# ACT's copy of the next item's scores, taken in front of an item's exponent in the last sequence's stage

## The chip, the cores and the metric

The kernel runs on one core of a Trainium2 chip. The metric is the time of one execution in microseconds (us). A core has five engines that this text names as the profile does: PE (TensorE, matmuls; its weight loads are PEld), DVE (VectorE), ACT (ScalarE), POOL (GpSimd) and SP (SyncE, which issues DMAs). Each engine works through its own list of instructions in order; they meet through semaphores.

## What is computed

A tower of five parts over 4 sequences of 746 frames with 128 channels: a convolution front end, attention with a mask, a memory of 16384 rows found by product keys, attention over the 16 largest scores, and a mixture of 8 experts of which two count for each row. The change lies in the fourth part:

```python
# x: (n, m, c) = (4, 746, 128); h = 8 heads of d = 16; topk = 16; scale = c ** -0.5
qkv = x @ w_qkv + b_qkv
logit = jnp.einsum('bmd,bld->bml', qd * scale, kd)
_, idx = lax.top_k(logit, topk)
k_sel = jax.vmap(lambda kk, ii: kk[ii])(k, idx)
v_sel = jax.vmap(lambda vv, ii: vv[ii])(v, idx)
aw = jnp.einsum('bmd,bmkd->bmk', q * scale, k_sel)
aw = jax.nn.softmax(aw, axis=-1)
out = jnp.einsum('bmk,bmkd->bmd', aw, v_sel)
```

The kernel does not gather. For one head and 125 rows it computes all 746 scores, and takes the exponent of all of them and of those that are not among the 16 largest; the difference is what the softmax keeps.

## The kernel before

Rows are cut into tiles of 125, six to a sequence, 24 in all. An item is one head of one tile, so the fourth part has 192 items, numbered from 0; a tile is 8 items in a row. Items 0 to 143 (the first three sequences) run among the work of the memory. Items 144 to 191, the last sequence, have a stage of their own, in which the engines do little else. D_ITEMS is 144 and ITEMS1 is 192.

There is no scheduler: each engine's program is written out by hand as Python loops, and its instructions run in that order. An item n of this stage passes through these hands:

- PE, `tick1`: the scores of item n + 2 (L522 for 512 columns and L528 for the other 234), then the transposes of item n - 1 (L546), then the product with the values of item n - 2 (L564). The scores go into two sets of PSUM banks in turn, and s_ready is raised by each of the two matmuls. Behind `tick1` stand pieces that belong to finished tiles or to the experts' gates: L574, L582 and L591 (a tile's output), L493 and L817 (turning x and the router's logits), L835 (spreading a gate's weights, `gates`). All of these take PSUM bank 5 (BANK_X), and wait until the one who used it last has freed it.
- ACT, `copy_scores(n)` (L959): waits for both matmuls, copies the 746 scores from PSUM to `s1[n % 2]` in SBUF, and raises s_here.
- DVE, `top16_alone(n)`: waits for s_here in `scores_read` (L1322), finds the 8 largest (L1362), writes the negated largest to `negmax` and raises s_max (L1363), replaces these 8 (L1365), finds the next 8 (L1366) and replaces those (L1367), which raises s_rest. What is left is `w_rest[n % 4]`. Then `item_end` may do pieces for finished tiles: divide (L1374, L1375), addition into h_tok (L1383), statistics and normalisation (L1286 to L1300), router (L1725 and on).
- ACT, `exp_all_alone(n)` (L976): waits for s_max, takes the exponent of all scores into `pr[n % 3]`. `exp_rest(n)` (L982): waits for s_rest, takes the exponent of `w_rest`, and raises both_exp.
- POOL (L1863): subtracts the second from the first and raises p_ready.
- PE transposes the difference; ACT, `move(1, n)` (L993), copies the transposed piece out of PSUM; PE multiplies it with the values.

Between L976 and L993 of an item ACT may have `between_items` and `gates`: `finish_copy` (L999, waits for o_ready, the last product of a tile), `finish_back` (L1005), the root of a variance (L936), a copy of x (L942), the exponent of the router (L1179), and `gates` (L1185), which copies the spread weights out of bank 5 and frees it.

The semaphore e_ready is raised in the first three sequences by `exp_all` and lowered by DVE; at item 144 it is zero again.

Of the kernel before, what the change touches and what calls it, by code (L numbers as in the profile page):

```python
# [38 lines left out]
SCALE1 = C ** -0.5  # L39
# [23 lines left out]
def audio_tower(nc, t):  # L63

    with ExitStack() as ctx:
        def sb(name, shape, dt=F32):
            return ctx.enter_context(nc.sbuf_tensor(name, shape, dt))

        def sem(name):
            return ctx.enter_context(nc.semaphore(name))  # L70
# [32 lines left out]
        negmax = sb("negmax", [ROWS, 4])  # L103
# [27 lines left out]
        def col(name, i=0):  # L131
            return cols[:, COL[name] + i:COL[name] + i + 1]
# [15 lines left out]
        def s1_banks(n):  # L148
            return BANK_Y if alone(n) and n % 2 else 0
# [41 lines left out]
        e_ready = sem("e_ready")  # L191
# [160 lines left out]
        def ticks0(k):  # L352
            if k < K_TILE1:
                return range(SOLO + k - K_FIRST, SOLO + k - K_FIRST + 1)
            if k == K_TILE1:
                return TICKS_TILE1

            j, n, total = k - C_STEPS.start, len(C_STEPS), columns0_until(TICKS0 + 1)
            return range(*(next(i for i in range(TICKS_TILE1.stop, TICKS0 + 2) if columns0_until(i) * n >= total * part)
                           for part in (j, j + 1))) if j < n else range(0)  # L360
# [15 lines left out]
        ITEMS1, D_ITEMS = TILES * B, TILES * (B - 1)  # L376
# [33 lines left out]
        def gating(n):  # L410
            return [GATES[n - D_ITEMS]] if n - D_ITEMS in GATES else []
# [512 lines left out]
        def _(act):  # L924
# [30 lines left out]
            def copy_scores(n):  # L955
                act.wait_ge(s_ready, 2)
                act.sem_inc(s_ready, -2)
                at_s = 512 * s1_banks(n)
                act.copy(s1[n % 2][:, 0:T_REAL], psum[0:ROWS, at_s:at_s + T_REAL]).then_inc(s_here, 1)  # L959
# [13 lines left out]
            def exp_all_alone(n):  # L973
                act.wait_ge(s_max, 1)
                act.sem_inc(s_max, -1)
                act.activation(pr[n % 3][:, 0:T_REAL], s1[n % 2][:, 0:T_REAL], ACT.Exp,  # L976
                               bias=negmax[:, n % 3:n % 3 + 1], scale=SCALE1)

            def exp_rest(n):
                act.wait_ge(s_rest, 1)  # L980
                act.sem_inc(s_rest, -1)
                act.activation(w_rest[n % 4], w_rest[n % 4], ACT.Exp,  # L982
                               bias=negmax[:, n % 3:n % 3 + 1], scale=SCALE1).then_inc(both_exp, 1)

            def move(layer, n):
                act.wait_ge(t_ready, 1)
                act.sem_inc(t_ready, -1)
                if layer == 0:
                    w = ROWS * chunks0[n // H % TPB]
                    act.copy(pt[n % 2][:, 0:w], bank[BANK_PT][0:ROWS, 0:w]).then_inc(pt_ready, 1)  # L990
                else:
                    two = psum[0:ROWS, 512 * BANK_PT:512 * (BANK_PT + 2)].rearrange("p (a n) -> p a n", a=2)
                    act.copy(pt[n % 2].rearrange("p (a n) -> p a n", a=2),  # L993
                             two[:, :, 0:375]).then_inc(pt_ready, 1)
# [131 lines left out]
            for j in range(2 * B):  # L1126
# [5 lines left out]
                               bias=col("tok_b")).then_inc(y_relu, 1)  # L1132
# [48 lines left out]
            def gates(b, i, f, bk):  # L1181
                begin, end = ((0, GROUP), (GROUP, T_PAD))[f]
                act.wait_ge(gate_here, 1)
                act.sem_inc(gate_here, -1)
                act.copy(gate[:, i, T_PAD * b + begin:T_PAD * b + end],  # L1185
                         bank[bk][:, 0:end - begin]).then_inc(bank_free[bk], 1)

            def between_items(n, fin, second):
                for _ in at1(n, "copy"):
                    finish_copy(o_sb1)  # L1190
                for _ in at1(n, "move"):
                    finish_back(fin)
                for b in preparing(n, "root"):
                    root(TPB * b, TPB * (b + 1))
                for f, bk in ((0, BANK_X), (1, second)):
                    for b in preparing(n, "copy", f):
                        copy_part(xT[:, T_PAD * b:T_PAD * (b + 1)], f, bk)
                for b in preparing(n, "exp"):
                    gate_exp()

            for k in range(K_FIRST, K_END):
                early, n = ticks0(k), k - A1_AT
# [32 lines left out]
            for n in range(D_ITEMS, ITEMS1 + 2):  # L1235
                if D_ITEMS < n <= ITEMS1:
                    exp_rest(n - 1)
                if n < ITEMS1:
                    exp_all_alone(n)
                    between_items(n, BANK_X, BANK_X)  # L1240
                    for b, i, f in gating(n - 2):
                        gates(b, i, f, BANK_X)
                if D_ITEMS < n:
                    move(1, n - 2)
                if n + 1 < ITEMS1:
                    copy_scores(n + 1)
            finish_copy(o_sb1)

# [15 lines left out]
            for g in range(GROUPS):  # L1264
                for m in range(FCH):
# [3 lines left out]
                                   bias=col("b1", m)).then_inc(g_ready, 1)  # L1269
# [661 lines left out]
```

## Time and profile before

| | us |
|---|---|
| median of 3 runs | 2911.78 |
| lowest, highest | 2910.76, 2917.47 |
| the profiled execution | 2903.54 |
| its span, first to last instruction | 2901.7 |

| engine | busy in the span, us | share |
|---|---|---|
| PE | 2159.3 | 74% |
| DVE | 2114.8 | 73% |
| POOL | 1819.3 | 63% |
| ACT | 1588.0 | 55% |

The page of the profile gives busy time by engine and by line, and the idle time just before an instruction with what ended it. Where the releaser is written "DVEq L1322", the engine's own queue stood at a wait in line 1322. Shares over the whole span mix stages with different limits, so a stage has to be read by its own stretch. A row of the timeline has the start, the duration, the engine, the line, the operation, what it writes and reads by the program's names, how many instructions were merged, and in brackets the idle time before it. Merged matmuls such as "x2" are one product in two passes. "att" holds `s1`, `pr` and `pt`, "stage" holds `w_rest`.

### The profile page before, as it was taken

To read this page: it belongs to the slowest core of one execution; us is meant where nothing else is said; L and a number is where in the kernel's file an instruction comes from. 1 tells how busy PE (TensorE), PEld (TensorE's weight loads), DVE (VectorE), ACT (ScalarE), POOL (GpSimd) and SP (SyncE) were. 2 spreads that over 40 slices of the span, in tenths; PEclk is the share of its full clock that TensorE was granted. 3 is DMA by queue.
4 is the path that set the end of the run, shared out by engine and by line. 5 is a ranking of instruction groups with operands and counts; after the bars stand their busy time and mean duration, and the time that the engine had idled before them with its cause. 6 is when DMAs were issued, how large, how long until landed. Compare 5 with 4: busy or idle time off the path is not lost. (4 is left out here: it accounts for less than half of the span.)

```text
span 2901.7 us, 46519 instructions
## 1 busy us (share of the span) xinstructions
PE 2159.3 (74%) x11968; PEld 1443.1 (50%) x11968; DVE 2114.8 (73%) x8381; ACT 1588.0 (55%) x3472; POOL 1819.3 (63%) x1780
## 2 busy tenths in 40 slices
PE   4667778776776677767678876766666777789998
PEld 2444545554455555545555554545445455544443
DVE  3354555544689888878889897888876787867776
ACT  2245444553555565646556664655555566756665
POOL 0165657766677777777777777677773122356776
PEclk8688778887878898879888887888887887899999
DMA  3032323333333333333333333333331100000000
GB/s 69 21 100 77 90 80 100 108 88 92 94 98 105 106 103 104 102 99 101 103 102 102 104 104 98 91 103 105 103 104 56 60 3 3 1 1 4 8 4 8
DMA packets 91899, 217.92 MB, mean 75 GB/s; under 512 B 37664, under 2 KB 40891, under 8 KB 91397
## 3 DMA queue, kind: packets, MB, share of 16 engines
q0 software_dynamic: 73728, 201.42, 24.0%
q1 hardware_dynamic: 17503, 13.49, 1.9%
q8 instruction: 102, 1.67, 0.2%
q14 instruction: 144, 1.18, 0.1%
q10 hardware_dynamic: 422, 0.16, 0.0%
HBM read 210.35 MB, written 1.53 MB: 73 GB/s over the span
## 5 line engine op out<-in xcount | busy, mean ns | idle before, releaser
L1853 POOL DMA_INDIRECT arena<-in_tables,idx x1536 | 1502.1, 978 | 711.1 <-issue 452.8
L1103 ACT ACTIVATE arena<-arena,vals 125x128 f32<-125x128 f32 x1536 | 462.8, 390 | 9.3 <-ACTq L1099 4.9
L722 PE MATMUL psum<-arena,ident 125*125 125x128 f32 (+1 forms) x2624 | 379.7, 304 | 2.0 <-PEq L719 2.0
L1568 DVE CUSTOM_DVE_ANT_0 arena<-arena,xn 125x128 f32<-125x128 f32 x1536 | 340.6, 287 | 41.7 <-DMA arena<-in_tables,idx 38.3
L722 PEld LDWEIGHTS psum<-arena,ident 125*125 125x125 f32 x2624 | 344.6, 196 | 40.1 <-issue 22.8
L546 PEld LDWEIGHTS psum<-ident,att 125*125 125x125 f32 x1560 | 267.7, 232 | 187.8 <-issue 180.8
L522 PE MATMUL psum<-QK,q_slot 128*125 128x512 f32 x384 | 264.9, 779 | 108.4 <-PEq L521 108.4
L970 ACT ACTIVATE att<-att,negmax 125x746 f32<-125x746 f32 x144 | 131.7, 915 | 367.2 <-ACTq L969 367.0
L546 PE MATMUL psum<-ident,att 125*125 125x125 f32 x1560 | 285.5, 321 | 54.8 <-PEq L540 52.5
L564 PE MATMUL psum<-att,v_b 125*17 125x125 f32 x3120 | 275.0, 303 | 47.6 <-PEq L559 47.6
L1869 POOL TENSOR_TENSOR att<-att 128x500 f32<-128x500 f32 x192 | 238.3, 1245 | 110.8 <-POOLq L1868 110.1
L1828 DVE TENSOR_TENSOR att<-psum,arena 128x1000 f32<-128x1000 f32 x192 | 229.0, 1199 | 101.1 <-DVEq L1827 100.1
L1268 ACT ACTIVATE att<-att,cols 128x1000 f32<-128x1000 f32 x192 | 215.8, 1128 | 115.7 <-ACTq L1267 115.5
L1316 DVE CUSTOM_DVE_ANT_0 att<-psum,stage 125x375 f32<-125x375 f32 (+3 forms) x144 | 75.6, 526 | 254.6 <-DVEq L1313 248.6
L528 PE MATMUL psum<-QK,q_slot 128*125 128x234 f32 x384 | 140.1, 452 | 155.4 <-PEq L527 153.4
L1863 POOL TENSOR_TENSOR att<-att,stage 125x746 f32<-125x746 f32 x48 | 78.7, 1640 | 252.2 <-POOLq L1861 252.2
L564 PEld LDWEIGHTS psum<-att,v_b 125*17 125x17 f32 x3120 | 153.3, 105 | 142.2 <-issue 115.3
L906 PE MATMUL psum<-att,arena 128*128 128x500 f32 x384 | 194.2, 587 | 11.4 <-PEq L905 11.3
L891 PE MATMUL psum<-xT,arena 128*128 128x500 f32 x384 | 192.7, 585 | 0.0
L952 ACT ACTIVATE att<-att,negmax 125x375 f32<-125x375 f32 (+3 forms) x144 | 84.6, 588 | 192.9 <-ACTq L951 192.5
L965 ACT COPY att<-psum 125x512 f32<-125x512 f32 (+1 forms) x288 | 134.9, 469 | 91.0 <-ACTq L964 88.7
L1354 DVE SCALAR_TENSOR_TENSOR att<-att 125x250 f32<-125x250 f32 (+1 forms) x432 | 159.8, 413 | 32.5 <-DVEq L1350 32.0
(199 smaller groups left out, 3605.5 us busy)
## 6 DMA issues: line engine op xcount, KB each, us to landing
arena<-in_tables,idx POOLq DMA_INDIRECT x1536
q_slot<-QK SPq DMA_DIRECT2D x336, 7.8 KB
arena<-in_W SPq DMA_DIRECT2D x2, 2048.0 KB, 10.0
arena<-in_x SPq DMA_DIRECT2D x5, 186.5 KB
stage<-in_mask SPq DMA_DIRECT2D x1, 793.5 KB
q_slot<-qk_late SPq DMA_DIRECT2D x48, 7.8 KB
pkwq<-in_pkwq SPq DMA_DIRECT2D x1, 512.0 KB, 13.8
pkkeys<-in_pkkeys SPq DMA_DIRECT2D x1, 512.0 KB, 14.1
```

The lines of the kernel that those rows point to most:

```text
L522: pe.matmul(bank[s1_banks(n)][0:ROWS, :], lhsT, KT[:, 0:512], start=True, stop=True).then_inc(s_ready, 1)
L546: ins = pe.transpose(dst, pr[n % 3][:, ROWS * c:ROWS * (c + 1)], ident[0:ROWS, 0:ROWS])
L564: ins = pe.matmul(bank[BANK_O][row:row + VW, column:column + ROWS], v_n[:, h, c, :], pt[n % 2][:, ROWS * c:ROWS * (c + 1)], start=(c < 2), ...
L722: ins = pe.matmul(sum_bank[:, 0:C * w], ident[0:ROWS, 0:ROWS], G[0:ROWS, c, r:r + w, C:2 * C] if w > 1 else G[0:ROWS, c, r, C:2 * C], star ...
L891: pe.matmul(bank[m % FF_RING][:, 0:GROUP], w1[:, m, :], xT[:, g * GROUP:(g + 1) * GROUP], start=True, stop=True).then_inc(z_ready, 1)
L906: pe.matmul(y_bank[g % 2][:, 0:GROUP], w2[:, m, :], g_sum[m % FF_RING], start=(m == 0), stop=(m == FCH - 1)).then_inc(chunk_done, 1)
L1103: ins = act.activation(up, up, ACT.Copy, scale=vals[:, k:k + 1])
L1268: act.activation(zg[m % FF_RING], zg[m % FF_RING], ACT.Gelu, bias=col("b1", m)).then_inc(g_ready, 1)
L1568: ins = dve.tensor_tensor_reduce(down, down, xn2[:, g % 3, :], 1.0, 0.0, ALU.mult, ALU.add, xdot[:, k:k + 1])
L1828: dve.tensor_tensor(zg[m % FF_RING], bank[m % FF_RING][:, 0:GROUP].unsqueeze(1).to_broadcast([C, 2, GROUP]), gate[:, :, g * GROUP:(g + 1) ...
L1853: pool.indirect_dma_start(out=G[:, c, r, :], out_offset=None, in_=t["tables"], in_offset=bass.IndirectOffsetOnAxis(ap=idx[p][:, k:k + 1], ...
L1869: pool.tensor_tensor(g_sum[m % FF_RING], zg[m % FF_RING][:, 0, :], zg[m % FF_RING][:, 1, :], ALU.add).then_inc(gs_ready, 1)
```

## The change

ACT's loop over the items of the last sequence takes the copy of item n + 1 behind `exp_rest(n - 1)` and in front of `exp_all_alone(n)`; before, it stood at the end, behind `move(1, n - 2)`. For n = 144 it stays at the end. The copy for item n + 1 overwrites the buffer that the exponent of item n - 1 reads, so a wait stands in front of it that this exponent is done; `exp_all_alone` raises e_ready for it.

```diff
@@ -974,7 +974,7 @@
                 act.wait_ge(s_max, 1)
                 act.sem_inc(s_max, -1)
                 act.activation(pr[n % 3][:, 0:T_REAL], s1[n % 2][:, 0:T_REAL], ACT.Exp,
-                               bias=negmax[:, n % 3:n % 3 + 1], scale=SCALE1)
+                               bias=negmax[:, n % 3:n % 3 + 1], scale=SCALE1).then_inc(e_ready, 1)
 
             def exp_rest(n):
                 act.wait_ge(s_rest, 1)
@@ -1235,6 +1235,9 @@
             for n in range(D_ITEMS, ITEMS1 + 2):
                 if D_ITEMS < n <= ITEMS1:
                     exp_rest(n - 1)
+                if D_ITEMS < n and n + 1 < ITEMS1:
+                    act.wait_ge(e_ready, n - D_ITEMS)
+                    copy_scores(n + 1)
                 if n < ITEMS1:
                     exp_all_alone(n)
                     between_items(n, BANK_X, BANK_X)
@@ -1242,7 +1245,7 @@
                         gates(b, i, f, BANK_X)
                 if D_ITEMS < n:
                     move(1, n - 2)
-                if n + 1 < ITEMS1:
+                if n == D_ITEMS:
                     copy_scores(n + 1)
             finish_copy(o_sb1)
```

On ACT around item 154, from the exponent of the rest of item 153 (L982) on, with the end of tile 18 (L999), the root of a variance (L936) and a gate (L1185). Before:

```order
L982 ACTIVATE stage<-stage,negmax 125x746
L976 ACTIVATE att<-att,negmax 125x746
L999 COPY stage<-psum 128x500
L936 ACT_TABLE_LOAD
L936 ACTIVATE std<-std 125x6
L1185 COPY arena<-psum 128x250
L993 COPY att<-psum 125x750
L959 COPY att<-psum 125x746
L982 ACT_TABLE_LOAD
```

Now:

```order
L982 ACTIVATE stage<-stage,negmax 125x746
L959 COPY att<-psum 125x746
L976 ACTIVATE att<-att,negmax 125x746
L999 COPY stage<-psum 128x500
L936 ACT_TABLE_LOAD
L936 ACTIVATE std<-std 125x6
L1185 COPY arena<-psum 128x250
L993 COPY att<-psum 125x750
L982 ACT_TABLE_LOAD
```

The copy of item 155's scores (L959) has moved past five pieces: the exponent of item 154, the tile's copy, the root with its table load, the gate's copy and L993.

On ACT around item 170, from the exponent of the rest of item 169 on, with a tile's copy (L999), a gate (L1185) and, an item later, the router's exponent (L1179). Before:

```order
L982 ACTIVATE stage<-stage,negmax 125x746
L976 ACTIVATE att<-att,negmax 125x746
L999 COPY stage<-psum 128x500
L1185 COPY arena<-psum 128x500
L993 COPY att<-psum 125x750
L959 COPY att<-psum 125x746
L982 ACTIVATE stage<-stage,negmax 125x746
L976 ACTIVATE att<-att,negmax 125x746
L1179 ACTIVATE lg<-lg 125x48
L1185 COPY arena<-psum 128x250
```

Now:

```order
L982 ACTIVATE stage<-stage,negmax 125x746
L959 COPY att<-psum 125x746
L976 ACTIVATE att<-att,negmax 125x746
L999 COPY stage<-psum 128x500
L1185 COPY arena<-psum 128x500
L993 COPY att<-psum 125x750
L982 ACTIVATE stage<-stage,negmax 125x746
L959 COPY att<-psum 125x746
L976 ACTIVATE att<-att,negmax 125x746
L1179 ACTIVATE lg<-lg 125x48
```

Here the copies of items 171 and 172 have moved, each in front of an exponent. The lists of the other engines are as before.

## Rows read from the trace of the kernel before

**Rows 1.** Busy time by stretch: start:end, length, then each engine, granted PE clock, DMA

```profile
2294.00:2541.60 247.60, 191.04 (x1214) 133.55 (x1210) 199.77 (x389) 164.56 (x220) 76.94 (x47) 0.84 0.05 18
2541.60:2901.70 360.10, 341.18 (x891) 158.30 (x890) 247.02 (x245) 227.95 (x210) 240.07 (x193) 0.98 0.02 5
```

**Rows 2.** Groups by line in the last sequence's stage: busy, mean ns, idle before

```profile
L1362 DVE MAX8 m<-att 125x8 f32<-125x746 f32 x48 | 44.9, 935 | 25.4 <-DVEq L1322 25.0 <-issue 0.2
...
L982 ACT ACTIVATE stage<-stage,negmax 125x746 f32<-125x746 f32 x48 | 44.2, 920 | 25.1 <-ACTq L981 25.0
L976 ACT ACTIVATE att<-att,negmax 125x746 f32<-125x746 f32 x48 | 44.0, 917 | 38.8 <-ACTq L975 38.8
L993 ACT COPY att<-psum 125x750 f32<-125x750 f32 x50 | 38.8, 776 | 13.1 <-ACTq L987 13.1
L959 ACT COPY att<-psum 125x746 f32<-125x746 f32 x48 | 37.7, 786 | 1.0 <-ACTq L957 1.0
```

**Rows 3.** DVE's first pass: items 144, 146 to 148, 154 to 156, 160, 170 to 172, 179

```profile
2294.02 0.94 DVE L1362 MAX8 m<-att 125x8 f32<-125x746 f32 x1 [1.79 <-DVEq L1322]
...
2302.59 0.93 DVE L1362 MAX8 m<-att 125x8 f32<-125x746 f32 x1
2307.86 0.94 DVE L1362 MAX8 m<-att 125x8 f32<-125x746 f32 x1 [0.90 <-DVEq L1322]
2312.40 0.94 DVE L1362 MAX8 m<-att 125x8 f32<-125x746 f32 x1 [0.16 <-DVEq L1322]
...
2343.63 0.94 DVE L1362 MAX8 m<-att 125x8 f32<-125x746 f32 x1
2352.32 0.94 DVE L1362 MAX8 m<-att 125x8 f32<-125x746 f32 x1 [4.31 <-DVEq L1322]
2360.10 0.92 DVE L1362 MAX8 m<-att 125x8 f32<-125x746 f32 x1
...
2379.43 0.94 DVE L1362 MAX8 m<-att 125x8 f32<-125x746 f32 x1 [0.44 <-DVEq L1322]
...
2427.46 0.94 DVE L1362 MAX8 m<-att 125x8 f32<-125x746 f32 x1 [0.53 <-DVEq L1322]
2436.82 0.94 DVE L1362 MAX8 m<-att 125x8 f32<-125x746 f32 x1 [4.99 <-DVEq L1322]
2441.45 0.94 DVE L1362 MAX8 m<-att 125x8 f32<-125x746 f32 x1 [0.26 <-DVEq L1322]
...
2480.62 0.94 DVE L1362 MAX8 m<-att 125x8 f32<-125x746 f32 x1 [2.16 <-DVEq L1322]
```

**Rows 4.** ACT in the timeline at items 146, 154 and 170

```profile
2302.80 0.92 ACT L982 ACTIVATE stage<-stage,negmax 125x746 f32<-125x746 f32 x1 [0.86 <-ACTq L981]
2303.95 0.92 ACT L976 ACTIVATE att<-att,negmax 125x746 f32<-125x746 f32 x1 [0.23 <-ACTq L975]
...
2345.00 0.92 ACT L976 ACTIVATE att<-att,negmax 125x746 f32<-125x746 f32 x1 [0.31 <-ACTq L975]
2348.04 0.58 ACT L999 COPY stage<-psum 128x500 f32<-128x500 f32 x1 [2.12 <-ACTq L998]
...
2351.28 0.80 ACT L959 COPY att<-psum 125x746 f32<-125x746 f32 x1
...
2433.71 0.58 ACT L999 COPY stage<-psum 128x500 f32<-128x500 f32 x1 [3.97 <-ACTq L998]
```

**Rows 5.** PE in the timeline: scores of items 148, 155, 156, 171 and 172

```profile
2309.09 0.83 PE L528 MATMUL psum<-QK,q_slot 128*125 128x234 f32 x2
...
2342.16 1.19 PE L835 MATMUL psum<-ident,p_i 125*128 125x125 f32 x4 [4.38 <-PEq L485]
...
2344.85 0.98 PE L528 MATMUL psum<-QK,q_slot 128*125 128x234 f32 x2
...
2347.03 0.88 PE L564 MATMUL psum<-att,v_b 125*17 125x125 f32 x12
...
2354.19 0.56 PE L528 MATMUL psum<-QK,q_slot 128*125 128x234 f32 x2
...
2430.76 0.98 PE L528 MATMUL psum<-QK,q_slot 128*125 128x234 f32 x2
...
2437.52 0.99 PE L528 MATMUL psum<-QK,q_slot 128*125 128x234 f32 x2
```

**Rows 6.** Busy time by stretch around item 155's scores; the granted clock stands behind POOL

```profile
2343.00:2346.00 3.00, 3.00 (x8) 1.84 (x8) 2.71 (x6) 2.23 (x3) 1.13 (x1) 0.50 0.00 0
```

## The prediction

> **What bounds the kernel now.** The profile's chain of waits that ended last holds one closing instruction only, so it is no help; the argument goes by stretches. First the table by stretches [rows 1]: from 2294.0 us to 2541.6 us, 247.6 us long, runs the last sequence's stage, with DVE busy 199.8 us (81%), ACT 164.6 us, TensorE 191.0 us; behind it stand 360.1 us of the expert layers, in which nothing of the change runs. Whatever the stage gains or loses moves the rest of the program as a whole: the copies in question end with item 191, and the experts start only when its output has been made.
>
> Second, the groups by line [rows 2]. In this stage DVE finds the 16 largest scores of one item after another (48 items, 144 to 191), four passes of some 0.93 us each. Its first pass (L1362) stood idle for 25.4 us, 25.0 of it at the wait for the copied scores (L1322), in 26 waits. ACT has time to spare: its four instructions of an item take 0.92, 0.92, 0.79 and 0.78 us, and it waited 38.8 us ahead of L976 alone. So DVE bounds the stage, and what stops it is the copy L959, which stands last in an item's work on ACT.
>
> Third, the starts of L1362 in time [rows 3]. Undisturbed, DVE takes 4.29 us an item (two items in 2302.59 - 2294.02 = 8.57 us). Item 147 starts 5.27 us behind item 146, item 148 4.54 us behind that, item 155 8.69 us behind item 154, item 171 9.36 us behind item 170, item 172 another 4.63 us on, item 179 waits 2.16 us. These are the terms.
>
> **How much of the 25.0 us the copy's place is to blame for.** 1.79 us belong to item 144, whose copy does not move. After a divide or the router DVE shows 0.53 or 0.54 us at the same line although the copy had long ended, since it first runs its own settling waits: six times, of which one is shown; after an addition into h_tok 0.44 us, five times, one of them free of any copy wait [rows 3]. So 25.0 - 1.8 - 6 x 0.54 - 5 x 0.44 = 17.8 us stay. Where DVE does not wait, its next pass starts some 0.08 us before the last one's end; 15 waits break this overlap, which makes 1.2 us. One wait of 0.2 us is labelled as issue, and three of 0.05 are not listed. Together **19.4 us** is the most that the move can bring.
>
> **What is moved.** The instructions on all engines are the same, and the order on DVE, TensorE, GpSimd and SyncE too, so no DMA and no queue of them changes place. On ACT, L959 for item n+1 goes from behind L993 to in front of L976 of item n. One wait on e_ready is added in each of 46 items, for the exponent of the item before. What is queued behind it is all of ACT's item. That exponent ended some 2 us earlier (it starts 1.36 us after DVE's first pass of its item and takes 0.92 us [rows 3, 4], and the L982 ahead of the new wait comes only after DVE's 4.29 us), so nothing is waited for. The trace has no such wait alone; the nearest row is the 0.23 us that L976 shows for a wait, a decrement and their latency, so between 0 and 46 x 0.23 = 10.6 us of ACT's time, hidden in its idle 25.1 and 38.8 us [rows 2]. I take it as nothing, and as a part of the 0.36 us below if that cover were gone.
>
> In the usual item DVE's first pass starts at 2302.59. L982 starts at 2302.80, the copy would follow at 2303.63 and be over by 2304.4, where it now ends only after L993 at the close of the item; DVE next wants it at 2306.88. Its price: L976 starts at about 2304.3 instead of 2303.95 [rows 4], so 0.36 us later, and so do all copies behind it that TensorE waits for.
>
> **What is late next: TensorE's scores.** The copy for n+1 now stands behind L982 of n-1 and needs both score matmuls (L522, L528), in front of which TensorE often waits for ACT: to get back bank 5, which ACT's gate copies (L1185) free. I add 0.13 us from a matmul's end to ACT's start (L564 ends at 2347.91, L999 starts at 2348.04 [rows 4, 5]) and 0.24 us from the copy's end to DVE's start (L959 ends at 2352.08, DVE starts at 2352.32 [rows 3, 4]). With the copy's 0.79 us the first pass can start 1.16 us behind the end of L528. The places:
>
> - Item 148: L528 ends at 2309.92 [rows 5]; the gate copy that freed its bank comes 0.36 us later, so 2310.28 + 1.16 = 2311.44. DVE alone would be there at 2302.59 + 2 x 4.29 = 2311.17. Lost: 0.27 of the 1.23 us.
> - Item 155: L528 ends at 2345.83, DVE could start at 2346.99; its own pace gives 2343.63 + 4.29 = 2347.92. The whole 4.40 us is won. The exponent of item 154 runs at about 2346.7 instead of 2345.00, still ahead of the L999 at 2348.04, which waits for TensorE's values; therefore neither TensorE nor the table load behind L999 comes later.
> - Item 156: L528 ends at 2354.75, so 2355.91. DVE: 2347.92 + 7.78 (a normalisation lies between, the old distance from 2352.32 to 2360.10) = 2355.70. Lost: 0.21.
> - Items 171 and 172: L528 ends at 2431.74, so item 171 starts at 2432.90 instead of 2436.82. L999 at 2433.71 keeps its time. The next L528 ends at 2438.51, so item 172 starts at 2439.67 instead of 2441.45, where DVE's own pace would have had 2437.19. Of 5.41 us (9.36 + 4.63 - 2 x 4.29) only 1.78 are won, **3.63 lost**: TensorE waits there for a gate copy behind L999, and L999 for TensorE.
> - Item 180, behind the wait of 2.16 us at item 179: the pattern of 148 and 156 again, 0.4 us lost as an estimate from these two and the 0.36 us.
>
> All the other small waits (1.6 us at items 162 and 163, 0.3 to 0.8 us at the tiles' ends) fall away: there L528 ends over 1.16 us before DVE is ready. Sum: 19.4 - 0.27 - 0.21 - 3.63 - 0.4 = 14.9, say **15 us**.
>
> TensorE's clock bears on the largest loss. After an idle 4.38 us [rows 5] it had a granted clock of 0.50, the lower level of 1.2 GHz, from 2343 to 2346 us [rows 6], and L528 took 0.98 instead of 0.56 us [rows 5]; item 172's stood at 0.99 too. I keep that price, since TensorE's waits ahead of it stay. The Trainium skill, page TensorE: Matmul & The Clock Gate, section HAM oscillation, says that idle gaps bring the array back to the half rate; by it, a TensorE that no longer idles at item 170 would finish item 172's scores faster, by the rows some 1.2 us, and the gain would be 16 us.
>
> A rule speaks against the move. An instruction that waits on ACT holds all that stands behind it, also what is ready: L999 stood 2.12 us and held L959 for item 155, whose scores had been there since 2345.83 [rows 4, 5]. The same will hold for L976 behind a waiting copy. The Trainium skill states it on the same page, section Architectural detail: ACT's and DVE's queues are strictly first in, first out; by it alone the waits would only change owner, which is the second rival below.
>
> **The rivals.** *All of it is won* (19.4 us): if TensorE is earlier at item 172 too. Against it stands the circle of L999 and the gate copy. 2911.78 - 19.4 = 2892.4 us.
> *TensorE's scores take over* (half the gain, some 7 us): the delayed exponents (item 147's would start at about 2311.1, behind the copy that starts at 2310.41, when 2302.59 + 4.29 + 1.36 = 2308.24 would do) delay GpSimd's subtraction, the transposes and the bank copies so that the next items wait too. For it: four of my places already lose something. Against it: after each of them ACT has 4.29 us for 3.0 us of work and is back within two items. It gives 2911.8 - 7 = 2905 us.
> *Slower*: the ring from L976 over L993 and TensorE back to ACT is the real bound, and each item pays the 0.36 us that the exponent comes later: 47 x 0.36 = 17 us, 2928.7 us. It decides if ACT's wait ahead of L976 is not slack; at 38.8 us in 47 waits it is.
> *Nothing moves*: if DVE's waits at L1322 were not the copy's. In the rows each long one ends 0.24 us behind an L959, so this is hardly open.
>
> **How the numbers follow.** The profiled execution took 2903.54 us (span 2901.7 and 1.8 around it), so it would be 2888.5 us after; the median of the runs shown lies 8.2 us higher, at 2911.78 (2910.76 to 2917.47), and I set the forecast against it: 2911.8 - 15 = **2897 us**. Chances: the forecast 0.60, all won 0.14, half the gain 0.20, nothing or slower 0.06. The range runs from 2889 us (all won, and some of the spread towards the profiled execution) to 2906 us (half the gain). A measurement of this kernel can tell some 0.3%, or 8.7 us, from no change: faster by more 0.78, within 0.19, slower 0.03.
>
> **What would show it.** L1362's idle time falls from 25.4 to some 12 us: 1.8 + 5.4 of its own overheads, and under 5 of waits. Item 155 starts 4.3 us behind item 154. The longest wait left is item 172's, 2 to 3 us, then item 171's, about 1.1. L976 waits less often for s_max and L959 waits now for TensorE. The stage lasts 232 to 233 us, and the part behind it still 360. It would be wrong if L1362 still had over 15 us, or if the part behind grew.

## The result, and the profile after

| | before | after |
|---|---|---|
| median of 8 runs, us | 2911.27 (2905.31 to 2922.45) | 2893.43 (2888.90 to 2900.63) |
| ratio, 95% interval | | 0.9936 (0.9922 to 0.9950) |
| the profiled execution, us | 2903.54 | 2890.46 |
| its span, us | 2901.7 | 2888.7 |

The kernel became 17.8 us faster, 0.64%; the forecast was 15 us and 2897 us. The changed kernel was timed twice more, beside other runs of the one before: 2902.5 against 2914.88 us, ratio 0.9956 (0.9939 to 0.9972), and 2896.52 against 2914.31 us, ratio 0.9939 (0.9920 to 0.9959). So 12 to 18 us.

The two profiled executions differ by 13.0 us of span only, and by more in the stage. In the changed kernel's profile all lines behind 1237 have moved by three: DVE's first pass is L1365, its wait L1325. In the kernels of the experiments they move by a few more. Busy time by stretch, with the columns of [rows 1]; the first stretch runs from item 144's first pass to item 191's, the second begins at the end of item 191:

```profile
2300.80:2524.40 223.60, 176.34 (x1195) 123.51 (x1190) 194.34 (x382) 158.48 (x217) 75.17 (x46) 0.90 0.05 20
2528.50:2888.70 360.20, 340.53 (x893) 158.05 (x892) 247.25 (x246) 227.93 (x210) 240.15 (x193) 0.98 0.02 5
```

The part behind is as long as in [rows 1], 360 us. From the first start of the first pass to its last there are 2524.38 - 2300.81 = 223.57 us; before there were 243.14. The stage won 19.6 us. But it began 6.8 us later than in the trace of before, though nothing ahead of it was changed: 19.6 - 6.8 = 12.8, plus 0.2 us behind the stage, is the 13.0 us. DVE is now busy 87% of the stretch; before, between the same two starts, it was 81%.

Groups by line in the stage after, which answer to [rows 2]:

```profile
L982 ACT ACTIVATE stage<-stage,negmax 125x746 f32<-125x746 f32 x48 | 44.3, 922 | 25.0 <-ACTq L981 25.0
L976 ACT ACTIVATE att<-att,negmax 125x746 f32<-125x746 f32 x48 | 44.1, 919 | 6.7 <-ACTq L975 6.6
L993 ACT COPY att<-psum 125x750 f32<-125x750 f32 x50 | 39.0, 781 | 5.9 <-ACTq L987 5.9
L959 ACT COPY att<-psum 125x746 f32<-125x746 f32 x48 | 37.2, 775 | 32.3 <-issue 16.4 <-ACTq L957 15.9
```

```profile
L1365 DVE MAX8 m<-att 125x8 f32<-125x746 f32 x48 | 44.7, 931 | 8.6 <-DVEq L1325 8.5
```

DVE's idle time ahead of its first pass went from 25.4 to 8.6 us, of which 3.1 us belong to item 144. The rest are the 0.54 and 0.44 us that it shows after its own pieces, which never were the copy's. ACT's waiting changed its owner: it no longer waits for the maximum (L975, 38.8 to 6.7 us) but for TensorE's scores ahead of the copy (1.0 to 32.3 us). Half of that is labelled "issue", but of the 14 copies with this label 13 start 0.11 or 0.12 us behind the end of their L528, as those labelled as a wait do. The starts of the first pass, for items 144, 146 to 148, 154 to 156 and 170 to 172, answer to [rows 3]:

```profile
2300.81 0.94 DVE L1365 MAX8 m<-att 125x8 f32<-125x746 f32 x1 [3.10 <-DVEq L1325]
...
2309.38 0.93 DVE L1365 MAX8 m<-att 125x8 f32<-125x746 f32 x1
2313.66 0.93 DVE L1365 MAX8 m<-att 125x8 f32<-125x746 f32 x1
2318.05 0.94 DVE L1365 MAX8 m<-att 125x8 f32<-125x746 f32 x1
...
2348.44 0.93 DVE L1365 MAX8 m<-att 125x8 f32<-125x746 f32 x1
2352.72 0.93 DVE L1365 MAX8 m<-att 125x8 f32<-125x746 f32 x1
2360.44 0.92 DVE L1365 MAX8 m<-att 125x8 f32<-125x746 f32 x1
...
2425.34 0.94 DVE L1365 MAX8 m<-att 125x8 f32<-125x746 f32 x1 [0.54 <-DVEq L1325]
2429.64 0.93 DVE L1365 MAX8 m<-att 125x8 f32<-125x746 f32 x1
2433.91 0.93 DVE L1365 MAX8 m<-att 125x8 f32<-125x746 f32 x1
```

Item 155 follows 154 in 4.28 us (8.69 before), item 171 follows 170 in 4.30 (9.36), item 172 follows in 4.27 (4.63). In this execution DVE loses at the wait for the copy only 0.1 us at item 148 and 0.1 at item 164. ACT at items 145 and 170, which answers to [rows 4]:

```profile
2305.31 0.92 ACT L982 ACTIVATE stage<-stage,negmax 125x746 f32<-125x746 f32 x1 [1.55 <-ACTq L981]
2306.13 0.76 ACT L959 COPY att<-psum 125x746 f32<-125x746 f32 x1
2306.79 0.92 ACT L976 ACTIVATE att<-att,negmax 125x746 f32<-125x746 f32 x1
...
2427.60 0.78 ACT L959 COPY att<-psum 125x746 f32<-125x746 f32 x1 [2.22 <-ACTq L957]
2428.28 0.92 ACT L976 ACTIVATE att<-att,negmax 125x746 f32<-125x746 f32 x1
```

The copy follows L982 after 0.82 us, without a gap for the added wait, and the exponent of item 145 starts 1.69 us behind DVE's first pass (2305.10), 0.33 us later than the 1.36 of before. At item 170 the copy waited 2.22 us for TensorE and the exponent started 2.94 us behind the first pass, 1.58 us later than before, and DVE lost nothing there. TensorE around the gate's matmuls (L835) of item 168, and before them the scores of item 168; the two behind are item 171's, and answer to [rows 5]:

```profile
2411.07 2.07 PE L522 MATMUL psum<-QK,q_slot 128*125 128x512 f32 x2
...
2425.11 1.13 PE L835 MATMUL psum<-ident,p_i 125*128 125x125 f32 x8 [1.63 <-PEq L485]
2426.07 1.02 PE L522 MATMUL psum<-QK,q_slot 128*125 128x512 f32 x2
2426.93 0.56 PE L528 MATMUL psum<-QK,q_slot 128*125 128x234 f32 x2
```

In the trace of before, the same matmuls of the gate, and the first of item 172's scores:

```profile
2427.22 2.04 PE L835 MATMUL psum<-ident,p_i 125*128 125x125 f32 x8 [3.47 <-PEq L485]
...
2435.88 1.85 PE L522 MATMUL psum<-QK,q_slot 128*125 128x512 f32 x2
```

The granted clock stands behind POOL, as in [rows 6]: before, from 2427 us, and after, from 2425 us.

```profile
2427.00:2431.00 4.00, 3.78 (x11) 2.77 (x12) 3.10 (x7) 1.41 (x2) 1.50 (x1) 0.50 0.01 4
2425.00:2429.00 4.00, 3.79 (x30) 2.91 (x30) 3.22 (x7) 1.78 (x3) 1.51 (x1) 1.00 0.00 0
```

Item 171's scores took 1.02 and 0.56 us; before, the second of them took 0.98 [rows 5]. This is where the prediction missed, and what the experiments are about.

### The profile page after: what moved, and what is told of

It reads as the page before. It is cut to its first block and busy times, and to the rows that moved or that the text cites. A ratio compares the mean times of both kernels' runs of the same rounds, so it can differ in the third digit from the quotient of the medians.

```text
span 2888.7 us, 46519 instructions
## 1 busy us (share of the span) xinstructions
PE 2169.3 (75%) x11968; PEld 1454.5 (50%) x11968; DVE 2113.6 (73%) x8381; ACT 1584.8 (55%) x3472; POOL 1819.7 (63%) x1780
## 5 line engine op out<-in xcount | busy, mean ns | idle before, releaser
L722 PE MATMUL psum<-arena,ident 125*125 125x128 f32 (+1 forms) x2624 | 392.4, 311 | 1.9 <-PEq L719 1.9
L722 PEld LDWEIGHTS psum<-arena,ident 125*125 125x125 f32 x2624 | 357.8, 203 | 40.5 <-issue 23.7
L1571 DVE CUSTOM_DVE_ANT_0 arena<-arena,xn 125x128 f32<-125x128 f32 x1536 | 340.5, 286 | 42.2 <-DMA arena<-in_tables,idx 38.8
L522 PE MATMUL psum<-QK,q_slot 128*125 128x512 f32 x384 | 253.2, 747 | 101.0 <-PEq L521 101.0
L528 PE MATMUL psum<-QK,q_slot 128*125 128x234 f32 x384 | 142.4, 458 | 152.6 <-PEq L527 151.2
```

Source lines behind the costliest of these rows:

```text
L522: pe.matmul(bank[s1_banks(n)][0:ROWS, :], lhsT, KT[:, 0:512], start=True, stop=True).then_inc(s_ready, 1)
L722: ins = pe.matmul(sum_bank[:, 0:C * w], ident[0:ROWS, 0:ROWS], G[0:ROWS, c, r:r + w, C:2 * C] if w > 1 else G[0:ROWS, c, r, C:2 * C], star ...
L1571: ins = dve.tensor_tensor_reduce(down, down, xn2[:, g % 3, :], 1.0, 0.0, ALU.mult, ALU.add, xdot[:, k:k + 1])
```

## The experiments

All are read by the same measure: the start of item 144's first pass, and the time from there to item 191's. Each row is one profiled execution. The changed kernel has three of them; the kernel before has one, and the wait alone, whose copies all stand where they stood before, gives its stage a second time, 243.13 against 243.14 us.

| kernel | item 144 starts, us | the stage, us | the part behind, us | median, us |
|---|---|---|---|---|
| before | 2294.02 | 243.14 | 364.5 | 2911.27 |
| after | 2300.81 | 223.57 | 364.3 | 2893.43 |
| after, once more | 2303.88 | 227.24 | 364.3 | 2902.5 |
| after, a third time | 2306.09 | 227.03 | 361.6 | 2896.52 |
| only items 171 and 172 | 2305.74 | 241.36 | 364.1 | |
| the same with repeated products | 2304.54 | 237.81 | 364.5 | |
| copy behind the exponent | 2309.70 | 224.26 | 361.5 | 2896.89 |
| the wait alone | 2289.31 | 243.13 | 364.6 | |
| before, with repeated products | 2301.44 | 235.52 | 365.4 | |
| after, with repeated products | 2297.39 | 223.60 | 365.4 | 2892.29 |
| the copy done twice | 2293.91 | 232.75 | 361.5 | |
| behind the exponent, with repeated products | 2306.87 | 223.64 | 363.9 | 2891.81 |

### The changed kernel once more

No edit.

> The changed kernel once more. The last sequence's stage is measured from the first to the last start of DVE's first pass (items 144 and 191): 243.14 us before, 223.57 us after. In the two profiles item 144 started at 2294.02 us before and at 2300.81 us after, though nothing ahead of it was changed. Theory A (that start wanders from run to run and the stage does not): the stage lasts 223.6 us within 0.5, and item 144 starts at another time than 2300.8 us, anywhere from 2290 to 2305 us. Theory B (the change itself makes the part ahead some 7 us longer): item 144 starts at 2300.8 us again, within 1 us.

Theory A holds for the start, 2303.88 us, but not for the stage: it lasted 227.24 us, 3.7 more than the first time. The starts of items 169 to 172:

```profile
2424.21 0.93 DVE L1365 MAX8 m<-att 125x8 f32<-125x746 f32 x1
2429.57 0.94 DVE L1365 MAX8 m<-att 125x8 f32<-125x746 f32 x1 [0.54 <-DVEq L1325]
2434.93 0.94 DVE L1365 MAX8 m<-att 125x8 f32<-125x746 f32 x1 [0.99 <-DVEq L1325]
2440.09 0.94 DVE L1365 MAX8 m<-att 125x8 f32<-125x746 f32 x1 [0.78 <-DVEq L1325]
```

Items 171 and 172 come 5.36 and 5.16 us behind the item ahead, 1.1 and 0.9 us over DVE's own pace; items 156, 164 and 180 lost another 0.4, 1.0 and 0.4. TensorE at the same place, with item 168's scores first:

```profile
2414.66 1.12 PE L522 MATMUL psum<-QK,q_slot 128*125 128x512 f32 x2
...
2429.33 2.04 PE L835 MATMUL psum<-ident,p_i 125*128 125x125 f32 x8 [4.53 <-PEq L485]
2431.17 1.91 PE L522 MATMUL psum<-QK,q_slot 128*125 128x512 f32 x2
2432.88 0.93 PE L528 MATMUL psum<-QK,q_slot 128*125 128x234 f32 x2
```

The same program, and the other way round: item 168's scores were fast here (1.12 us against 2.07), TensorE reached the gate's wait early and idled 4.53 us instead of 1.63, and came out of it with matmuls of twice the length. What the copy waits for thus depends on where TensorE's clock is low, and that differs between executions of one program. In all twelve profiles L835 began 0.23 or 0.24 us ahead of item 170's first pass: the end of this wait keeps its place against DVE, so a TensorE that comes earlier only idles longer.

### Only the copies of items 171 and 172

```diff
-                if D_ITEMS < n and n + 1 < ITEMS1:
+                moved = n in (170, 171)
+                if moved and D_ITEMS < n and n + 1 < ITEMS1:
                     act.wait_ge(e_ready, n - D_ITEMS)
                     copy_scores(n + 1)
...
-                if n == D_ITEMS:
+                if (n == D_ITEMS or not moved) and n + 1 < ITEMS1:
                     copy_scores(n + 1)
```

> Only the copies of items 171 and 172 are moved; all others stand where they stood before. Theory A (the prediction's working for this place holds for its premise, a TensorE that comes to the gate's matmuls of item 168 after 3.5 us of idleness and at the lower clock; in the whole change that premise was gone): of 5.41 us 1.8 are won, item 172 starts 12.2 us behind item 170, the stage lasts 241.4 us, L522 and L528 of item 171 take 1.9 and 0.98 us. Theory B (the working was wrong in itself, whatever the clock): all 5.4 us are won, item 172 starts 8.6 us behind item 170, the stage lasts 237.7 us.

Items 170 to 172, and TensorE from the gate's matmuls on:

```profile
2441.79 0.94 DVE L1366 MAX8 m<-att 125x8 f32<-125x746 f32 x1 [0.54 <-DVEq L1326]
2446.73 0.94 DVE L1366 MAX8 m<-att 125x8 f32<-125x746 f32 x1 [0.56 <-DVEq L1326]
2451.91 0.94 DVE L1366 MAX8 m<-att 125x8 f32<-125x746 f32 x1 [0.81 <-DVEq L1326]
```

```profile
2441.55 1.90 PE L835 MATMUL psum<-ident,p_i 125*128 125x125 f32 x8 [2.89 <-PEq L485]
2443.25 1.91 PE L522 MATMUL psum<-QK,q_slot 128*125 128x512 f32 x2
...
2449.36 1.02 PE L522 MATMUL psum<-QK,q_slot 128*125 128x512 f32 x2
```

Item 172 started 10.12 us behind item 170, between the two theories (12.2 and 8.6). Item 171's scores were slow, as A has it, but item 172's ran at the full rate, which in the trace of before they did not. So 1.6 us were lost instead of 3.6. The idle time ahead of item 172's gate matmuls does not tell the two apart: it was 1.84 us here and 1.78 before. The stage's 241.36 us agree with A's 241.4 by chance: 3.9 us were won here; at items which this kernel leaves alone, 1.9 more than before were lost at item 163, 0.3 at item 155 and 0.4 at item 168, and 0.7 less at item 176.

### The same, with TensorE kept at work

```diff
                 tick1(n, K_END)
+                for _ in range(2 if n == 168 else 0):
+                    values(1, n - 2, False)
```

> As the kernel with only the copies of items 171 and 172 moved; beside that TensorE repeats the product with the values of item 166 (12 matmuls, 0.82 us) twice where it would idle for 3.5 us ahead of the gate's matmuls of item 168. Theory A (the clock is what cost 3.6 us at item 172): the matmuls behind run at the higher clock, L522 and L528 of item 171 take 1.02 and 0.56 us, item 172 starts 8.6 to 9.6 us behind item 170, the stage lasts 237.7 to 238.7 us. Theory B (the clock does not matter, the order of the waits does): as without the repetition.

```profile
2433.94 2.10 PE L564 MATMUL psum<-att,v_b 125*17 125x125 f32 x36
2437.89 1.13 PE L835 MATMUL psum<-ident,p_i 125*128 125x125 f32 x8 [1.84 <-PEq L485]
2438.85 1.02 PE L522 MATMUL psum<-QK,q_slot 128*125 128x512 f32 x2
```

```profile
2438.13 0.94 DVE L1368 MAX8 m<-att 125x8 f32<-125x746 f32 x1 [0.54 <-DVEq L1328]
2442.42 0.93 DVE L1368 MAX8 m<-att 125x8 f32<-125x746 f32 x1
2446.70 0.93 DVE L1368 MAX8 m<-att 125x8 f32<-125x746 f32 x1
```

With 24 needless matmuls in the gap, L835 took 1.13 us instead of 1.90 and L522 1.02 instead of 1.91, and item 172 started 8.57 us behind item 170, DVE's own pace. Theory A: the clock costs what is lost at items 171 and 172. The circle of waits is still there and just has room: in the changed kernel's first profile item 172's L528 ended at 2432.67 us, so that by the prediction's 1.16 us DVE could have started at 2433.83, and it started at 2433.91. This is one execution, but all four kernels with repeated products at this place had item 171's scores at 1.02 and 0.56 us, and in six of the eight profiles without them its L522 took 1.81 to 1.91 us.

### The kernel before, with TensorE kept at work

The same repetition in the kernel before, behind items 152, 160, 168 and 176, with no copy moved.

> The kernel before, unmoved, in which TensorE repeats a product with values (12 matmuls, 0.82 us) twice behind tick1 of items 152, 160, 168 and 176, where it would idle for 2 to 4.5 us. Theory A (a part of DVE's waits of before, 4.4 us at item 155 and 5.1 us at item 171, is TensorE's lower clock): item 155 starts 6.5 to 7.8 us behind item 154 instead of 8.69, item 171 starts 6.9 to 7.7 us behind item 170 instead of 9.36, the stage lasts 238 to 240 us. Theory B (they come from the copy's place alone): the stage lasts 243 us.

```profile
2432.53 0.94 DVE L1364 MAX8 m<-att 125x8 f32<-125x746 f32 x1 [0.54 <-DVEq L1324]
2439.33 0.94 DVE L1364 MAX8 m<-att 125x8 f32<-125x746 f32 x1 [2.42 <-DVEq L1324]
2443.62 0.93 DVE L1364 MAX8 m<-att 125x8 f32<-125x746 f32 x1
```

```profile
2432.30 1.12 PE L835 MATMUL psum<-ident,p_i 125*128 125x125 f32 x8 [2.19 <-PEq L485]
2433.26 1.02 PE L522 MATMUL psum<-QK,q_slot 128*125 128x512 f32 x2
```

The stage fell from 243.14 to 235.52 us, more than theory A had asked for. Item 155 came 6.45 us behind item 154 (8.69), item 171 6.80 us behind item 170 (9.36), item 172 4.29 behind that (4.63), item 179 5.07 us behind 178 (6.54). These are 6.6 of the 7.6 us; another 0.7 is item 184's, ahead of which nothing is repeated. So of the 19.6 us that the move won in the first trace, some 6.6 to 7.6 were also to be had from the clock without it, by one profile of each.

### The changed kernel, with TensorE kept at work

The same repetition in the changed kernel.

> The changed kernel with the same repeated products. Its stage lasted 223.57 us in one execution and 227.24 us in another, with losses at items 156, 164, 171, 172 and 180. Theory A (these losses are items whose scores TensorE makes at the lower clock): none of them is over 0.5 us, the stage lasts 223.4 to 224.0 us. Theory B (they are of another origin): the stage lies between 223.6 and 227.3 us as before, with 0.9 us or more lost at item 164, 171 or 172. In the whole time 0 to 4 us are too little to be told.

The stage lasted 223.60 us; items 164, 171, 172 and 180 came at DVE's pace, and the one wait for the copy left was 0.36 us at item 148, where nothing is repeated ahead of it. Theory A. The ratio was 0.9929 (0.9908 to 0.9950), which can't be told from the changed kernel's.

### The wait alone

```diff
                 if D_ITEMS < n and n + 1 < ITEMS1:
                     act.wait_ge(e_ready, n - D_ITEMS)
-                    copy_scores(n + 1)
...
-                if n == D_ITEMS:
+                if n + 1 < ITEMS1:
                     copy_scores(n + 1)
```

> The wait on e_ready and the count that the exponent raises are added, and the copy stays where it stood before. Theory A (the wait is met some 2 us before it is reached and costs nothing): the stage lasts 243.1 us as before, within 0.5 us, and up to 2 us more where TensorE's clock is low at other items than in the trace of before. Theory B (each such wait holds ACT for some 0.1 to 0.2 us, and DVE waits for ACT's copy at some 19 items): 2 to 4 us longer at those items.

The stage lasted 243.13 us, and the waits of before are back at their places (4.33 us at item 155, 5.01 at item 171). ACT's group of L976 there:

```profile
L976 ACT ACTIVATE att<-att,negmax 125x746 f32<-125x746 f32 x48 | 44.0, 918 | 38.4 <-ACTq L975 29.0 <-issue 9.4
```

9.4 us of its idle time now have another label, 0.2 us for each of the 46 items, but the sum is 38.4 us as against 38.8 [rows 2]: what the wait costs is hidden in a wait that is there anyway. Theory A. This run took 2898.82 us in all, 4.7 us less than the profiled execution of before, and item 144 had started 4.7 us earlier, at 2289.31 us; the whole time of one execution says nothing about this change.

### The copy behind the exponent

```diff
-                if D_ITEMS < n and n + 1 < ITEMS1:
-                    act.wait_ge(e_ready, n - D_ITEMS)
-                    copy_scores(n + 1)
                 if n < ITEMS1:
                     exp_all_alone(n)
+                    if D_ITEMS < n and n + 1 < ITEMS1:
+                        act.wait_ge(e_ready, n - D_ITEMS)
+                        copy_scores(n + 1)
                     between_items(n, BANK_X, BANK_X)
```

> The copy of item n + 1 stands behind the exponent of item n and in front of the pieces between, with the wait on e_ready; so the exponent comes no later than before. Theory A (what matters is only that the copy no longer stands behind the pieces and L993): the stage lasts 223.6 us within 1, as with the whole change. Theory B (the exponent that comes 0.36 us later is what keeps TensorE busy up to its waits, and so its clock high): TensorE falls to the lower clock at item 170 again, and 1 to 4 us are lost at items 171 and 172.

224.26 us, with 0.7 us lost at item 148 and 0.3 at item 156, none at 171 and 172. Theory A, as far as one profile goes: it is enough that the copy comes ahead of the pieces between and of L993. The ratio was 0.9937 (0.9919 to 0.9954), the changed kernel's within the noise. That the order never brings the lower clock back is not shown: TensorE stayed at the higher one here, as it did in one of three profiles of the changed kernel.

### The copy done twice

```diff
                     act.wait_ge(e_ready, n - D_ITEMS)
+                    act.wait_ge(s_ready, 2)
+                    at_s = 512 * s1_banks(n + 1)
+                    act.copy(T(1)[:, 0:T_REAL], psum[0:ROWS, at_s:at_s + T_REAL]).then_inc(act_self, 1)
                     copy_scores(n + 1)
+                    act.wait_ge(act_self, 1)
+                    act.sem_inc(act_self, -1)
```

> The changed kernel in which ACT copies each item's scores twice, first into a buffer that nobody reads, so the exponent comes another 0.7 us later in each item. Theory A (ACT's time is slack in this stage, as its idle time says): the stage lasts 223.6 to 229 us. Theory B (the ring of exponent, subtraction, transposes and L993 is the bound next to DVE, the prediction's slower rival): 46 x 0.7 = 32 us more, 255 us.

The stage lasted 232.75 us, 5.5 to 9.2 us more than with one copy: outside of A's range, and far from B's 255. ACT's two copies there, the added one (L1242) below:

```profile
L959 ACT COPY att<-psum 125x746 f32<-125x746 f32 x48 | 38.1, 794 | 1.0 <-ACTq L957 1.0
L1242 ACT COPY att<-psum 125x746 f32<-125x746 f32 x46 | 35.9, 781 | 31.2 <-PE psum L528 31.1
```

Most items still took 4.28 us. The loss sits behind TensorE's waits for bank 5: 1.7 us at item 148, 1.3 at 156, 1.0 at 164, 1.3 and 1.6 at 171 and 172, 1.1 and 1.2 at 180 and 181, and 0.3 to 0.7 at 160, 176 and 184; item 173 came 1.3 us sooner than in the first trace. So ACT's slack is real in the usual item and thin there; of the 31 us added (46 times the 0.67 us between the starts of the two copies) 82% found cover if 227.2 us is the one to compare with, 70% if 223.6 is. Item 171's scores were at the lower clock (L522 took 1.81 us), which speaks for the first. The run does not part two causes: where the scores are late, the first copy delays the second, and so DVE, by 0.67 us, whatever the exponent does.

### A third time, and the two best together

> The changed kernel a third time, in more rounds, beside the next one. Theory A (the stage's length hangs on where TensorE's clock is low in an execution, the start on the part ahead): the stage lasts 223.5 to 227.5 us, item 144 starts anywhere from 2289 to 2310 us, the part behind item 191 takes 361.5 or 364.3 us, 15 to 22 us less than before over all rounds. Theory B (one of the two lengths was chance): 223.6 us again.

227.03 us, with 1.0 us lost at item 164, 1.1 and 0.9 at 171 and 172, and 0.6 at 156: theory A, and the second trace's pattern. The part behind took 361.6 us.

The last kernel has the copy behind the exponent and the repeated products.

> The copy behind the exponent and in front of the pieces between, together with the repeated products behind tick1 of items 152, 160, 168 and 176: the two variants that looked best. Theory A (DVE's own pace is reached, nothing more is to be had from the copy or the clock): the stage lasts 223.5 to 224.3 us, the whole time is that of the changed kernel or up to 3 us less, which these rounds can't tell. Theory B (there is more to gain): the stage lasts under 222 us.

223.64 us, so theory A: DVE is at its own pace but for 0.7 us at item 148, ahead of which nothing is repeated. In time it gave 2891.81 us, ratio 0.9921 (0.9903 to 0.9939), beside 0.9939 (0.9920 to 0.9959) for the changed kernel in the same set. It may be faster; these runs can't tell.

## Why the prediction was right, and where it missed

**The time.** 2893.43 us lies in the range of 2889 to 2906, and a gain of 12 to 18 us in three sets stands against the forecast of 15. The sign was as forecast: faster by more than 0.3%.

**What bounds the stage, and by how much the copy is to blame.** Right. 19.4 us was given as the most that the move can bring; the first trace won 19.6, which is 0.2 over that bound, the two others 15.9 and 16.1. The part behind kept its 360 us.

**The added wait is free.** Right, and shown by the wait alone. The row bounded it by 0.23 us for an item; it is 0.2 us, under ACT's other waits.

**The exponent 0.36 us later.** Measured 0.33 us, and without effect on DVE in the usual item.

**What is lost at items 148, 156 and 180** (0.27, 0.21, 0.4 us). In the first trace 0.1, 0, 0; in the second 0, 0.4, 0.4. The right size, but none of them is a fixed cost.

**Items 171 and 172: 3.63 us lost.** This is the step that failed, in the words "I keep that price, since TensorE's waits ahead of it stay". The loss was 0.0 us in the first trace and 2.0 in the two others. The working's 3.63 us are 1.15 at item 171 (2432.90 against 2427.46 + 4.29) and 2.48 at item 172.

- Item 171. TensorE idled 3.47 us ahead of the gate's matmuls before. In the first trace this became 1.63 us, the scores ran at the higher clock, and nothing was lost. In the two others it became 4.53 us, the scores were as slow as before, and 1.1 us were lost, as priced.
- Item 172. The wait ahead of its scores did stay, 1.78 us before and 1.84, 1.81 and 1.84 after, and the price did not: its L522 took 1.02 us in all three traces, where it had taken 1.85, and 0.9 us were lost at most. With the copies of just these two items moved it took 1.02 as well, and with the wait alone 1.83. What made it slow where both copies stood last is open; the idle time ahead of it is not enough to tell.

With TensorE kept busy, nothing was lost at either item. What the prediction took for a circle of two waits (L999 for TensorE, TensorE for the gate's copy) costs nothing at the higher clock.

The Trainium skill, page TensorE: Matmul & The Clock Gate, section HAM oscillation, names idle gaps as what brings back the half rate. The trace agrees at item 171: 1.63 us of idleness ahead of L835 and 1.13 us for it, 4.53 us and 2.04 us for it in another execution. Across kernels the length of the gap alone does not sort it: 2.19 us were followed by fast matmuls in the kernel before with repeated products, 2.27 us by slow ones with the doubled copy. The prediction had drawn 1.2 us from this rule; of the 3.6 us, all were won in the first trace and 1.7 in the others.

**"All the other small waits fall away."** Nearly: item 164 lost 1.0 us in the second and third trace, which the working had not named. It is again an item behind TensorE's wait for bank 5.

**The forecast rows.** L1362 was to idle some 12 us; it was 8.6 in the first trace and 13.6 in the second. The longest wait left was to be item 172's with 2 to 3 us; there was none in the first trace, and in the second 0.78 us, behind 0.99 us at item 171. The stage was to last 232 to 233 us, counted to the end of item 191 as in [rows 1]; it lasted some 228 us in the first trace, and some 231.5 in the two others. That the working's 4.5 us of losses come near the 3.7 of the second trace is in part luck: 1.7 us too much at items 171 and 172 stand against 1.0 too little at item 164.

**The rivals.** All of it won, given a chance of 0.14, is what the first trace shows for the stage; the gains of the other two, 15.9 and 16.1 us, lie between it and the forecast. Half the gain, given 0.20, did not come: the delayed exponents made no chain of waits, and each loss stayed with its item or the next. From the rule that ACT's and DVE's queues are strictly first in, first out (the Trainium skill, page TensorE: Matmul & The Clock Gate, section Architectural detail) the prediction drew that the waits would only change their owner. The trace shows that for ACT: 38.8 us ahead of L976 became 6.7, and 32.3 us came up ahead of L959. For DVE it does not hold, as the copy waits while DVE works on the item before. The slower rival is refuted for a delay of 0.33 us in each item, and item 170 bore one of 1.58 us. At 1.0 us in each item, with the doubled copy, the stage was 5.5 to 9.2 us longer, at the items behind TensorE's waits, and not by the whole delay each.

## What to carry to other kernels

Where a queue is strictly in order, put the instruction that the bounding engine waits for ahead of those that feed engines with slack, and check the bounding engine's idle rows, not the sum of busy time. A stall priced from one trace holds only as long as the work ahead of it keeps its place: a matmul's time is read with the idle time ahead of it, and both ends of the clock belong in the range. A change inside one stage is best measured by the stage's own length; here it varied by 4 us in three profiles of the changed kernel, while its start wandered by 20 in the twelve profiles.

## What was not expected of the hardware

- The part ahead of the stage, in which GpSimd gathers 201 MB, ended anywhere between 2289.3 and 2309.7 us in twelve profiles of kernels whose code there is the same. Between the profile of before and that of the wait alone it is the whole difference, 4.7 us. What makes it wander was not looked into.
- One program has stages of two lengths, 223.6 and 227.0 or 227.2 us, by the items at which TensorE's matmuls were slow. In the trace of before, the scores of one item took 1.85 to 1.91 and 0.98 us at the lower level of 1.2 GHz (granted clock 0.50 [rows 6]), and 1.02 and 0.56 us at the higher.
- In the changed kernel a slow stretch went with a fast one later: where item 168's scores took 2.07 us, TensorE came late to its next wait, idled 1.63 us, and item 171's scores were fast. Where they took 1.12 us, it idled 4.53 us and item 171's were slow. This is read from three executions of one program and was not tried apart, and it is no rule: in the trace of before item 168's scores took 2.07 us too, TensorE idled 3.47 us, and item 171's were slow.
- 24 needless matmuls in one gap made the kernel's stage shorter, and with four such gaps filled the stage of the kernel before was 7.6 us shorter, by one profile of each.
- The part behind item 191 took 361.5 or 361.6 us in three profiles, and 363.9 to 365.4 in the others. In those three the granted clock from 4.3 to 20 us behind the start of item 191's first pass was 0.97 or 0.98, in the changed kernel's first profile 0.83, in the one before 0.72. No experiment was made on it.
